# A state-space scan and a mixture of experts on one core: GpSimd multiplies two groups of states by C in one operation

**Profile.** The page is one execution under the profiler, slowest core; times in us unless marked ns, Lnnn a source line. Parts: engine busy times, 40 slices in busy tenths (PEclk is TensorE's granted clock), DMA queues, the critical chain, the costliest instruction groups (busy, mean ns, idle before and its releaser), DMA issues. The chain is left out here.

```text
span 725.3 us, 8676 instructions
## 1 busy us (share of the span) xinstructions
PE 549.2 (76%) x2318; PEld 376.7 (52%) x2318; DVE 464.7 (64%) x705; ACT 259.4 (36%) x435; POOL 360.0 (50%) x316
## 2 busy tenths in 40 slices
PE   4386667777798768788777478728999999999920
PEld 1131223354464435464445457626888888888810
DVE  0698998799997999989996349523333333333304
ACT  4446533742325723234340235113222222222203
POOL 0165867346578455587456215522454545445323
PEclk8577576998999988998999879958999999999985
DMA  2670410005001022011002882541333333333335
GB/s 92 145 254 1 95 21 28 3 0 117 0 2 58 1 64 52 1 30 29 1 0 20 120 353 88 87 125 37 58 47 57 48 57 51 54 52 53 38 72 182
DMA packets 37630, 47.06 MB, mean 65 GB/s; under 512 B 15008, under 2 KB 28512, under 8 KB 37184
## 3 DMA queue, kind: packets, MB, share of 16 engines
q1 hardware_dynamic: 29072, 36.24, 19.9%
q0 software_dynamic: 8512, 10.26, 9.0%
HBM read 26.40 MB, written 11.83 MB: 53 GB/s over the span
## 5 line engine op out<-in xcount | busy, mean ns | idle before, releaser
L1179 POOL TENSOR_TENSOR hc<-h,bc 128x512 f32<-128x512 f32 x128 | 167.1, 1312 | 159.4 <-DVE h L833 156.7
L833 DVE TENSOR_TENSOR_SCAN h<-bank,bx 128x512 f32<-128x512 f32 x128 | 154.7, 1211 | 5.5 <-ACT bank L698 5.5
L698 ACT ACTIVATE bank<-bank,aneg 128x512 f32<-128x512 f32 x128 | 84.0, 662 | 153.2 <-PE bank L435 153.1
L435 PE MATMUL bank<-hl_delta,sel 128*128 128x512 f32 x128 | 73.2, 572 | 68.3 <-DVE h L833 68.2
L584 PE MATMUL bank<-w,xbT 128*128 x468 | 121.2, 409 | 1.4 <-issue 1.4
L824 DVE TENSOR_TENSOR bx<-bank,bc 128x512 f32<-128x512 f32 x128 | 87.6, 687 | 18.3 <-PE bank L435 11.8
L584 PEld LDWEIGHTS bank<-w,xbT 128*128 128x128 f32 x468 | 87.6, 194 | 19.8 <-issue 2.1
L1218 POOL DMA_INDIRECT acc_rows<-ob,lst x39 | 61.7, 1582 | 71.7 <-ACT ob L773 55.5
L435 PEld LDWEIGHTS bank<-hl_delta,sel 128*128 128x128 f32 x128 | 28.1, 219 | 122.6 <-DVE h L833 109.7
L1077 DVE TENSOR_TENSOR ab<-bank,sg 128x512 f32<-128x512 f32 x39 | 27.0, 691 | 77.5 <-PE bank L584 76.8
L604 PE MATMUL bank<-w,aT 128*128 x312 | 74.0, 380 | 1.7 <-DVE aT L1083 1.7
(11 more groups left out here) (148 smaller groups left out, 722.5 us busy)
## 6 DMA issues: line engine op xcount, KB each, us to landing
w_raw<-in_w SPq DMA_DIRECT2D x16, 512.0 KB, 5.7
w<-in_w SPq DMA_DIRECT2D x1, 4096.0 KB, 13.5
xT<-in_xT SPq DMA_DIRECT2D x4, 512.0 KB, 4.9
wg_raw<-in_wgu SPq DMA_DIRECT2D x1, 2048.0 KB, 9.9
fin<-acc_rows SPq DMA_DIRECT2D x4, 512.0 KB, 5.4
out<-fin_o SPq DMA_DIRECT2D x4, 512.0 KB, 3.0
hl_delta<-hi_delta SPq DMA_DIRECT2D x6, 256.0 KB, 3.6
hl_delta<-lo_delta SPq DMA_DIRECT2D x6, 256.0 KB, 4.8
```

What stands on the lines that cost most here:

```text
L435: nc.tensor.matmul(ring[n % 2][:, :], sel[:, j, :], hl_flat[what][:, ds(par * 4 * L + c * L, L)], start=True, stop=True).then_inc(done, 1)
L698: act_(da[n % 2][:, :], da[n % 2][:, :], ACT.Exp, scale=aneg[:, n:n + 1]).then_inc(decay_ready, 1)
L833: nc.vector.tensor_tensor_scan(out=h[:, n % 4, :], data0=da[n % 2][:, :], data1=bx[:, n % 2, :], initial=0.0, op0=ALU.mult, op1=ALU.add).t ...
L1179: po.tensor_tensor(out=hc[:, n % 8, :], in0=h[:, n % 4, :], in1=bc_flat[:, ds(co, L)], op=ALU.mult).then_inc(hc_ready, 1)
```

**Starting point.**

- time, median of three: 723.77 us
- the profiled execution, its own time: 727.14 us
- its span: 725.3 us
- VectorE busy, of the span: 464.7 us (64%)
- GpSimd busy: 360.0 us (50%)
- TensorE busy: 549.2 us (76%)
- ScalarE busy: 259.4 us (36%)
- VectorE busy from 209 to 298 us (one batch of the scan): 81.39 of 89.00 us
- GpSimd busy in the same stretch: 54.69 us

**Task.**

```python
# x: (4, 512, 256); D_STATE 16, DT_RANK 64
xp = einsum('bld,pd->blp', x, W_x)                      # delta_p, B_proj, C_proj
delta = softplus(einsum('blr,dr->bld', delta_p, W_dt) + b_dt)
A_bar = exp(einsum('bld,dn->bldn', delta, A))
Bx = einsum('bld,bln->bldn', delta, B_proj) * x[..., None]
h = A_bar[t] * h + Bx[t]                                # a scan over l
y[t] = einsum('bdn,bn->bd', h, C_proj[t])
x = layernorm(x + (y + x * D))
# then a mixture of 8 experts, top 2, with a shared expert of 1024
x = layernorm(x + moe(x))
```

**Modification.** GpSimd does nothing for an even group but its side steps; at an odd group it waits for that group's scan and multiplies the even group and the odd one in one operation of 1024 elements, with C broadcast over the two, and adds 2 to the semaphore.

```diff
                 for n in groups:
-                    po.wait_ge(scanned, NG * b + n + 1)
                     if n == 0:
                         drain_of(po, b, "C")
-                    if not (isinstance(b, int) and NG * b + n < 8):
-                        po.wait_ge(y_quads, NQ * b + (n - 8) // 4 + 1)
-                    alone(po)
-                    po.tensor_tensor(out=hc[:, n % 8, :], in0=h[:, n % 4, :], in1=bc_flat[:, ds(co, L)],
-                                     op=ALU.mult).then_inc(hc_ready, 1)
+                    if n % 2:
+                        po.wait_ge(scanned, NG * b + n + 1)
+                        if not (isinstance(b, int) and NG * b + n < 8):
+                            po.wait_ge(y_quads, NQ * b + (n - 8) // 4 + 1)
+                        alone(po)
+                        both = bc_flat[:, ds(co, L)].unsqueeze(1).to_broadcast([P, 2, L])
+                        po.tensor_tensor(out=hc[:, n % 8 - 1:n % 8 + 1, :], in0=h[:, n % 4 - 1:n % 4 + 1, :], in1=both,
+                                         op=ALU.mult).then_inc(hc_ready, 2)
                     for m, name in side_steps(POOL_AT, b, n):
                         (prep if name in PREP_STEPS else post)(m, name)
```

**Outcome.** The kernel now needs 1.7% more time.

The changed kernel takes 738.68 us (median of four, 737.54 to 739.74), the kernel before 725.55 us (median of four, 723.22 to 731.02) in the same comparison; the ratio is 1.017, with a 95% interval of 1.0106 to 1.0234. The change makes the kernel slower. The profiled execution has a span of 737.2 us, against 725.3 us.

A forecast was written before the change was run, and what follows sets the result against it. VectorE was taken to set the scan stage's pace, with some operations blocked while GpSimd runs one. Losses of 22 us in four batches, less 2 to 4 us back and a little for overlap, gave +16 us: 740 us, range 727 to 748.

The forecast's parts named there:

- a held operation: Scan stage: some VectorE operations cannot run while GpSimd runs one; a 32-element multiply took 2.30 us beside GpSimd's 2.38 us.
- steps behind odd groups: Scan stage: VectorE steps with blocked operations after odd-numbered groups were to wait about 1.2 us longer, seven times per full batch.
- steps behind even groups: Scan stage: steps finding GpSimd idle; group 18 gains 1.8 us, group 24 gains 0.85, group 22 loses 0.4.
- the step ex: VectorE's step behind odd group 23, forecast to wait about 1.2 us longer.
- the ranks: VectorE's step behind odd group 25, forecast to wait about 1.2 us longer.
- The step behind group 18: The step called first, behind an even group, forecast to find GpSimd idle and gain 1.8 us.
- the first batch loses 7 us: The first of four batch losses in the scan stage: 7 + 6 + 6 + 3.5 = 22 us.
- four weight splits: Batch 0, groups 23 to 29: VectorE's weight splits behind odd groups, each forecast to wait about 1.2 us longer.
- earlier turns: turn0 and turn1 come about 1 us earlier, part of the 2 to 4 us forecast to come back.
- delays overlap: Scan stage: a little more was subtracted because some delays overlap, giving +16 us; no separate size was stated.
- the ring of four groups of states, h: Scan stage: the ring was to hold, with pair (4,5) ending about 2 us before scan 8 starts.
- The strongest way to the other side: Blocked VectorE operations slip in more cheaply, waits halve in number, earlier turns win: 721 us; no separate chance given.

**Why the prediction was right on the whole, and where it missed.**

The change makes GpSimd multiply two groups in one operation of about 2.4 us, behind each odd scan, and the kernel went from 725.55 to 738.68 us. The main cause is that certain operations of VectorE, once they have to wait for GpSimd, wait until its running operation has ended: with the same pairs handed over at the same points, but each pair issued as two operations of 512 elements, the kernel took 719.80 us, beside 722.36 us for the kernel before in that comparison. VectorE sets the pace of the scan stage, and its busy time there rose by 13.1 us. Point by point:

- **That VectorE sets the pace of the scan stage: right.** The stage grew by 11.7 us, which is VectorE's busy time up by 13.1 us and its idle time down by 1.4 us, with the same number of instructions; GpSimd's own busy time fell.
- **That a held operation waits for the whole of GpSimd's, whatever its own size: right.** An operation of four elements per partition took 2.28 us and ended 0.02 us after GpSimd's. The Trainium skill has the rule in "SBUF — State Buffer", in the section "Who interferes with whom": an operation of VectorE with two inputs in SBUF, beside an operation of GpSimd that reads SBUF, or one in a two-port mode, which a copy can enter, contends with GpSimd for a shared pair of ports, and the later one fully blocks. This trace agrees: operations with two inputs in SBUF were held, the scan and the multiply by B, which read one input from a bank, were not (1.21 and 0.69 us in every kernel). Small copies were held too (0.61 us before, 1.71 us after); that they ran in a two-port mode no run here shows.
- **That steps behind odd groups lose about 1.2 us and steps behind even groups gain: right from the second batch on, slightly too large.** The product that finishes the weights of the two experts (the step ex) lost 1.09 us, a copy in the ranks 1.09, the gating multiply behind group 19 1.11. The step behind group 18 lost both of its waits, 1.20 and 0.97 us falling to 0.19 each. The second and third batches cost VectorE 5.2 and 5.0 us, against the 6 forecast for each. (The gains named in the forecast add up to 2.25 us, not to the 2.4 used.) With the pairs shifted by one group the roles were exchanged: the multiply behind group 18 took 2.30 us, the one behind group 19 took 0.69 us, and the time was 727.70 us.
- **That the first batch loses 7 us, mainly because its four weight splits lose 1.2 us each: wrong, the step of the sum that failed.** VectorE's busy time in the first batch rose by 0.7 us. A weight split is a subtraction of 1024 elements behind an odd group; the four took 6.6 us before and 6.2 us after. One rose from 1.20 to 2.07 us, one fell from 2.99 to 1.74, and two stayed at 1.20 us. These two come right behind the scan on VectorE itself and start 0.29 us ahead of GpSimd's operation, so GpSimd is the one that waits (3.14 instead of 2.37 us). The same holds for the product delta*x of the first batch, 1.20 us in both kernels. The Trainium skill's sentence in "SBUF — State Buffer", section "Who interferes with whom", "Issue order, not op shape, decides who blocks", is what these rows show; the forecast priced all odd steps as if GpSimd were always first.
- **That 2 to 4 us come back from earlier turns and fewer waits of ScalarE and TensorE, and a little more because delays overlap: too large.** VectorE's idle time in the stage fell by 1.4 us. The stage grew by its busy time less that, so nothing shows an overlap. With the multiply cut to 8 of 512 steps in both kernels the changed one was 4.8 us faster: 2.3 us of that is a wait of VectorE behind GpSimd's gating multiply, which in the changed kernel is done before scan 18 ends. The forecast had this gain among its even groups.
- **That the ring of four groups of states, h, does not hold VectorE up: right.** Of the waits of the scans 0.2 us ended with GpSimd.
- **The sum.** The forecast counted 22 us of losses and took off about 6, to 16 us; measured were 13.1 us of losses and 1.4 us back in the stage, and 13.1 us between the two medians. That 740 us came so near to 738.68 us is in part luck: losses too large by 9 us, of which 6 lie in the first batch, and deductions too large by 4 to 5 us offset one another in part, and the kernel before took 725.55 us beside the changed one, not the 723.77 us that the forecast started from.
- **The strongest way to the other side, that VectorE slips its operations in cheaply and the kernel takes 721 us: it did not happen with one operation of 1024 elements.** It came near when the pair was issued as two operations, at 719.80 us: VectorE gets in between them.

TensorE's granted clock in the stage was 0.87 before and 0.84 after. It is not what made the kernel slower: TensorE can only cost time in this stage through VectorE's idle time, and that fell; the four runs of the changed kernel, at granted clocks from 0.862 to 0.885, lie within 2.2 us, the slowest of them at 0.880.

Behind the last scan the profiled executions took 338.1 us before and 337.3 us after, so nothing of the loss lies there. Bringing the multiply from 8 steps back to full width cost 31.3 us of the stage in the kernel before and 47.4 us in the changed one; the difference of 16.1 us, less 4.4 us that all else in the change gives back, is the 11.7 us that the stage grew. What stays open is the source of 2.1 of those 4.4 us, which are idle time of VectorE. Each of these stage times is from one profiled execution.

**What to carry to other kernels.**

Where VectorE is the limit and GpSimd runs beside it, price a longer GpSimd operation by the VectorE operations that start while it runs, not by the overhead saved: here 64 fewer operations of GpSimd made VectorE busy for 13.1 us longer. Look at the two timelines side by side, find which engine starts first at each step, and count a wait only for the later one. If two pieces of work are to be handed over together, issuing them as two operations keeps a point at which the other engine gets in.

**What the runs showed of the hardware that was not expected.**

- The hold goes both ways and by start: an operation of VectorE that started 0.29 us ahead stretched GpSimd's from about 2.37 to 3.14 us.
- Between two back-to-back operations of GpSimd a waiting operation of VectorE got in (a gating multiply in 1.71 us, GpSimd's two in 2.96 instead of 2.5 us), but the second could hold the next one of VectorE (an addition of 32 elements per partition took 1.24 us against 0.19).
- The operation of 1024 elements took 2.37 us undisturbed against 1.28 us for 512, so merging two saves about 0.19 us of GpSimd's time. With the multiply cut to 8 steps the scan stage of the kernel before was 31.3 us shorter, 29.2 us of it VectorE's busy time: that is what VectorE pays for a GpSimd operation that never was the limit.
- With the pairs shifted by one group TensorE waited 2.01 us for GpSimd, and behind the wait four matmuls took 3.77 us instead of 1.98, at a granted clock of 0.51 (1.2 GHz) instead of 1.00 (2.4 GHz). One late hand-over and the low clock together made VectorE wait 4.66 us instead of 1.26 us.
